# One image of each normalisation from GpSimd to ScalarE, one image of layer-0 statistics from ScalarE to VectorE

**Trace summary.** How to read it: one execution, slowest core, us unless ns; L and a number is a source line. 1 busy time by engine, 2 the same in 40 slices (tenths; PEclk the granted TensorE clock), 3 DMA queues, 4 the chain that set the end, 5 groups by cost and what they waited for, 6 DMA issues and landing times.

```text
span 1367.5 us, 41984 instructions
## 1 busy us (share of the span) xinstructions
PE 1283.9 (94%) x14848; PEld 719.1 (53%) x14848; DVE 1131.1 (83%) x1892; ACT 1175.9 (86%) x4770; POOL 1103.6 (81%) x1929
## 2 busy tenths in 40 slices
PE   0789999999999999999999999999999999999998
PEld 0245555555555555555554555555555555555555
DVE  3678988888988888898888898888889888888853
ACT  5699998999999989899898999999989989999750
POOL 2489888888988888888888898888888888889842
PEclk9999999999999999999999999999999999999999
DMA  9439988998998888898898899899889889988543
GB/s 379 190 98 313 328 313 309 313 313 296 332 307 316 313 311 299 311 334 303 310 315 308 292 329 324 302 314 316 306 303 337 302 307 312 316 305 305 194 152 149
DMA packets 124769, 402.48 MB, mean 294 GB/s; under 512 B 16528, under 2 KB 18064, under 8 KB 124560
## 3 DMA queue, kind: packets, MB, share of 16 engines
q1 hardware_dynamic: 124464, 399.79, 83.5%
q10 hardware_dynamic: 96, 0.01, 0.0%
HBM read 220.65 MB, written 176.16 MB: 290 GB/s over the span
## 4 chain that ended last, share of the span: by engine, by line
PE 64%; SPq 8%; DVE 7%; DMA 7%; issue 6%; ACT 4%; POOL 3%; ACTq 1%; DVEq 0%; POOLq 0%
PE conv L350 18%; PE conv L342 16%; PE conv L358 15%; PE conv L371 14%; DMA GAIN<-X 6%; SPq L186 6%; POOL XN L595 3%; DVE X L296 3%; DVE X L287 2%; SPq L195 2%; ACT XN L521 2%; DVE GAINS L254 1%; ACT ROWS L531 1%; DVE SCALE L279 1%; POOL SHIFT L592 1%
## 5 line engine op out<-in xcount | busy, mean ns | idle before, releaser
L595 POOL TENSOR_SCALAR XN<-X,NEG,SCALE 128x336 f32<-128x336 f32 x1792 | 1080.6, 621 | 0.2 <-issue 0.2
L342 PE MATMUL conv<-XN,W 64*56 64x448 f32 x3072 | 720.6, 540 | 35.8 <-DVE X L296 33.9
L350 PE MATMUL conv<-XN,W 64*56 64x448 f32 x3072 | 746.5, 541 | 0.1
L371 PE MATMUL conv<-XN,W 64*57 64x448 f32 x3072 | 724.7, 544 | 21.5 <-POOL XN L595 18.7
L358 PE MATMUL conv<-XN,W 64*56 64x432 f32 x3072 | 718.5, 528 | 0.0
L296 DVE TENSOR_TENSOR X<-conv,X 128x896 f32<-128x896 f32 x384 | 417.3, 1087 | 94.2 <-PE conv L358 93.6
L488 ACT ACTIVATE SKIP<-X 128x336 bf16<-128x336 f32 x1024 | 477.8, 469 | 3.0 <-issue 3.0
L287 DVE TENSOR_TENSOR X<-conv,X 128x896 f32<-128x896 f32 (+1 forms) x512 | 427.5, 835 | 17.8 <-PE conv L371 17.6
L358 PEld LDWEIGHTS conv<-XN,W 64*56 64x56 f32 x3072 | 237.5, 126 | 101.7 <-issue 54.7
L371 PEld LDWEIGHTS conv<-XN,W 64*57 64x57 f32 x3072 | 200.9, 128 | 165.2 <-issue 104.5
L350 PEld LDWEIGHTS conv<-XN,W 64*56 64x56 f32 x3072 | 220.4, 126 | 97.5 <-PE conv L342 27.5
(11 more groups left out here) (40 smaller groups left out, 552.9 us busy)
## 6 DMA issues: line engine op xcount, KB each, us to landing
X<-x SPq DMA_DIRECT2D x384, 448.0 KB, 6.0
out<-X SPq DMA_DIRECT2D x384, 448.0 KB, 4.6
W<-w SPq DMA_DIRECT2D x32, 1008.0 KB, 8.8
W<-w SPq DMA_DIRECT2D x32, 348.0 KB, 6.4
GAIN<-X SPq DMA_DIRECT2D x128, 21.0 KB
W<-ROWS SPq DMA_DIRECT2D x120, 1.3 KB
W<-ROWS ACTq DMA_DIRECT2D x8, 1.3 KB
MARKS<-marks SPq DMA_DIRECT2D x1, 57.5 KB, 6.5
```

What stands on the lines that cost most here:

```text
L342: nc.tensor.matmul(conv1[q // 2 % 2][LIVE[s], q % 2, 0:N], W1[u // 2 % 2][PART[s], c, 1, :], normalised(1, u)[PART[s], c].rearrange("p b v ...
L350: nc.tensor.matmul(conv1[q // 2 % 2][LIVE[s], q % 2, 0:N], W1[u // 2 % 2][PART[1 - s], c, 2 - 2 * s, :], normalised(1, u)[PART[1 - s], c]. ...
L371: nc.tensor.matmul(conv0[WIDE[s], n % 3, 0:N], W0[u // 2 % 2][PART[s], c, 0:OUT], normalised(0, u)[PART[s], c].rearrange("p b v -> p (b v) ...
L595: last = nc.gpsimd.tensor_scalar(normalised(l, u)[:, :, b, :], X[u % NX][:, :, b, :], NEG[l][u % 2][:, b:b + 1], SCALE[l][u % 2][:, b:b + ...
```

**Starting point.**

| what | before |
|---|---|
| median of three runs | 1370.98 us (1370.5 to 1371.47) |
| profiled execution, time | 1369.57 us |
| profiled execution, span | 1367.5 us |
| TensorE matmul busy | 1283.9 us, 94% |
| VectorE busy | 1131.1 us, 83% |
| ScalarE busy | 1175.9 us, 86% |
| GpSimd busy | 1103.6 us, 81% |
| one image normalised on GpSimd (L595), on ScalarE (L521) | 621 ns, 662 ns |
| one image of statistics on VectorE (L245) | 497 ns |
| one image of layer-0 statistics on ScalarE (L484 and L485, each with its accumulator read) | 467 + 187 ns, twice |

**Task.**

```python
def _gn(v, G=32, eps=1e-5):
    g = v.reshape(B_, G, C_ // G, H_, W_)
    m = jnp.mean(g, axis=(2, 3, 4), keepdims=True)
    s = jnp.var(g, axis=(2, 3, 4), keepdims=True)
    return ((g - m) / jnp.sqrt(s + eps)).reshape(v.shape)

# layer 0: + pe, depthwise convolution over all 56 rows (circular), + bias
x = x + _L0_conv_ref(_gn(x), L0_conv_pe, L0_conv_weight, L0_conv_bias)
# layer 1: depthwise 3x3 convolution, padding 1
x = x + _L1_conv_ref(_gn(x), L1_conv_k)
```

**Patch.** The layer-0 statistics of image 6 are taken by VectorE, whose third part of that work (the one at the start of a phase) then has four images instead of three. Image 13 of both normalisations is made by ScalarE, and the SHIFT tiles have three columns instead of two.

```diff
-STAT_IMAGES = (7, NB)
-POOL_IMAGES = 14
+STAT_IMAGES = (6, NB)
+POOL_IMAGES = 13
...
                 if exists(v - 1):
                     deviation(1, v - 1)
                 if exists(v + 2):
-                    statistics(0, v + 2, range(5, 7))
+                    statistics(0, v + 2, range(5, 6))
```

**After the run.** New time over old: 1.0047, so close to no change.

| | before | after |
|---|---|---|
| median of six runs | 1370.9 us (1369.88 to 1372.25) | 1377.68 us (1375.34 to 1379.68) |
| ratio | | 1.0047, 95% interval 1.0034 to 1.006 |
| profiled execution, time and span | 1369.57, 1367.5 us | 1378.5, 1376.4 us |
| ScalarE, GpSimd, VectorE busy | 86%, 81%, 83% | 86%, 75%, 84% |

The kernel became slower, by 6.8 us. The forecast was 18 us.

A forecast was written before the change was run, and what follows sets the result against it. The prediction took the closed loop through the GAIN transfer, with TensorE nearly filling each turn, to bound the kernel: 30 turns x 0.61 us = 18 us, and 1371 + 18 = 1389 us, range 1379 to 1394.

The forecast's parts named there:

- The loop scale, shift, ScalarE, ROWS, row copies, GAIN sets the turn, and no slack is left in it: VectorE's scale through GAIN's DMA, then TensorE's late matmul: a closed loop, so added time goes into every turn (40.3 us).
- The third image adds 0.61 us, half of the 1.23 us that two take: ScalarE's normalisation between shift and ROWS: two images took 1.23 us, so a third adds 0.61 us.
- hardly holds the TensorE queue: GpSimd loses 1.2 us of work per unit, but TensorE waits for it only 3.3 us in 15 waits over 600 us.
- the alternative in which the loss is absorbed: TensorE's waits for GpSimd, some 7 us in the run, vanish and ScalarE's lateness is absorbed: 1364 us; faster given 0.05.
- The statistics image that moves buys nothing on ScalarE and is swallowed by VectorE's wait for GAIN: ScalarE only idles longer before the shift; VectorE's extra image, about 0.44 us, fits in its 2.3 us wait for GAIN.
- Every turn takes the whole addition, 30 x 0.61 = 18 us: Rows are placed on the sync queue 30 times, each turn growing by the whole 0.61 us: 18 us in total.
- slack on the sync queue: Part of the third image may be won back where the sync queue waited for something else: about 1380 us.

**Why the direction of the prediction was right and its size was wrong.**

The pattern repeats in turns of 40 us, one for two units of work. The main cause of the measured outcome: ScalarE's third image of the layer-1 normalisation stands ahead of its copy of ROWS. Once in a turn of two units this copy releases four row copies and then the GAIN transfer on the sync queue; VectorE waits for GAIN with the adds behind it, and TensorE waits for those adds. The third image made this closed loop 0.56 us longer. With only that image put behind the ROWS copy the kernel took 1366.27 us instead of 1377.68, which is faster than the 1370.57 us of the kernel before. GpSimd's shorter work gave 0.13 us per turn back.

- **The loop scale, shift, ScalarE, ROWS, row copies, GAIN sets the turn, and no slack is left in it.** Right. The chain after passes through the same stations, the time from the scale to the start of GAIN rose from 5.20 to 5.76 us in the ordinary turn, the sync queue's wait for ROWS rose by 0.53 us per turn, and TensorE's wait behind VectorE rose from 33.9 to 46.4 us over 30 turns.
- **The third image adds 0.61 us, half of the 1.23 us that two take.** Slightly too large. Two images took 1.23 us and three 1.79, so the next one costs 0.56 us. One alone takes 0.66 and neighbours overlap by 0.1 us, so half of a pair, 0.61 us, is too much for one more. The Trainium skill, page "ScalarE: Activation LUTs", section "What ACT_TABLE_LOAD costs", states that back-to-back activations overlap by about 93 ns. The trace agrees, with 1.79 - 1.23 = 0.56 us beside 0.66 us for one alone. In 30 turns this is 1.5 us of the miss.
- **GpSimd's lighter load "hardly holds the TensorE queue", so nothing was credited for it.** This is the step that failed, and the largest part of the miss that the runs can name. The row was read (3.3 us in 15 waits in 600 us) and even priced at 7 us, but only inside the alternative in which the loss is absorbed, as if either the one or the other happened. Both happen, in different places of the same turn: ROWS once, the start of the other unit's layer-1 matmuls once. GpSimd's last image released those matmuls 0.05 us before they began, each turn; after the change 30 of 33 such waits were gone. The stretch from VectorE's sum of GAIN to the next scale, which holds that start, fell from 31.40 to 31.27 us, 0.13 us or 4 us in 30 turns. GpSimd itself was ready some 0.55 us earlier (20.74 us behind the sum instead of 21.29); the turn became shorter by less than the 0.2 us that TensorE had waited. Between whole kernels the worth was 4.6 us (third image in layer 0 alone, 1370.83 us, against third layer-1 image behind ROWS, 1366.27). So 4 to 5 of the 18 us that were forecast came back here.
- **The statistics image that moves buys nothing on ScalarE and is swallowed by VectorE's wait for GAIN.** Right in time, with a reason that left out a condition. That part alone took 1370.73 us, ratio 1.0 (0.9988 to 1.0011). On ScalarE it only lengthened the idle time before the shift, 0.37 to 0.75 us. On VectorE the image stands ahead of the wait for GAIN, but also ahead of an add that has to end before the GAIN transfer may start. That add had 0.42 us to spare and has 0.01 us left with this move alone. So the step held by a narrow margin that the prediction did not look for, and in part by luck.
- **Every turn takes the whole addition, 30 x 0.61 = 18 us.** The count was right, the sum lacked terms. An ordinary turn grew by 0.56 - 0.13 = 0.43 us, in 30 turns 13 us (40.0 us turns became 40.4). In the profiled runs all 30 turns grew by 11.2 us: in the 29 that can be divided, the GAIN transfers took 4.1 us less in all, and two turns with a longer stretch behind the sum took some 3 us more. The start was 1.1 us shorter and the end 1.1 us, which leaves 8.9 us of span. Neither is shown to come from GpSimd: the start was shorter still, by 1.9 us, with the statistics image moved alone. The medians differ by 6.8 us; the last 2 us are how the profiled executions lie among the others.

The same holds for the price by itself. With the third layer-1 image put behind ROWS the kernel took 11.4 us less, while 30 x 0.56 = 17 us left the path. In the profiled runs the stretch from scale to GAIN took 16.7 us less over 29 turns, but the GAIN transfers took 5.5 us more. That a transfer started later should land sooner looks like a second give-back that the prediction had not; it is seen in the traces only, and its cause is open.

The range, 1379 to 1394 us, lies above the 1377.68 us: its lower end allowed for slack on the sync queue and not for a gain on another engine. GpSimd's return alone would not have brought the sum under it. With 0.56 us for the third image and 4 us given back, 1371 + 17 - 4 gives 1384 us, an estimate from the measured stretches. The remaining 6 us lie in the GAIN transfers, the start and the end and the scatter of the executions. They have sizes here but no shown cause.

**What to carry to other kernels.**

Where work moves from one engine to another, credit the receiver's path and the giver's path both, per period, and then add; a wait of 0.2 us that recurs once in every turn is a term of the sum, and here it gave back 0.13 of 0.56 us. Do not credit more than that wait: GpSimd was ready 0.55 us earlier, and the turn did not follow. Ask not how busy the receiving engine is but what stands behind the new instruction in its queue: a small copy that starts a chain of DMAs belongs ahead of bulk work that nobody awaits. For the price of one more instruction in a row, take the difference between n and n + 1, or the start-to-start distance, not the mean of the group. And where a profile names the releaser that came last, look whether the wait became longer: the add here came last by 0.01 us and cost nothing.

**What the runs showed of the hardware.**

- ScalarE's images of 128x336 f32 last 0.66 us alone and 0.56 us each in a row. GpSimd's last 0.62 to 0.63 us, and 13 in a row take 7.88 us, 0.61 us each. So ScalarE is a little cheaper in a row, and by too little to matter here.
- Starting one small DMA held the sync queue 0.66 to 0.75 us, whether it moved 1.3 or 21 KB. The four row copies of 1.3 KB held it 2.85 us. From the start of the second GAIN transfer's issue to the landing of both took 2.55 us on the chain, 1.82 us of it behind that issue. The Trainium skill, page "DMA: Bandwidth & Descriptors", section "Anatomy of one DMA — SWDGE (gpsimd) path", gives a fixed cost of about 2.0 us per DMA on the path that GpSimd starts. No run here used that path; the times from the sync queue are near it.
